# Layer 1's attention: the polynomial exponential of one of three pairs on GpSimd, and another order of the PE work

### What does this kernel compute?

```python
def _L1_attn_ref(x, w_q, w_k, w_v, w_o):
    ...
    B, S, _ = x.shape
    q = (x @ w_q).reshape(B, S, N_HEAD, HEAD_DIM).transpose(0, 2, 1, 3)
    k = (x @ w_k).reshape(B, S, N_KV_HEAD, HEAD_DIM).transpose(0, 2, 1, 3)
    v = (x @ w_v).reshape(B, S, N_KV_HEAD, HEAD_DIM).transpose(0, 2, 1, 3)
    q = _apply_rope(q)
    k = _apply_rope(k)
    k = jnp.repeat(k, N_GROUP, axis=1)
    v = jnp.repeat(v, N_GROUP, axis=1)
    scale = 1.0 / jnp.sqrt(jnp.asarray(HEAD_DIM, dtype=x.dtype))
    scores = jnp.einsum('bhqd,bhkd->bhqk', q, k) * scale
    attn = jax.nn.softmax(scores, axis=-1)
    out = jnp.einsum('bhqk,bhkd->bhqd', attn, v)
    out = out.transpose(0, 2, 1, 3).reshape(B, S, D_MODEL)
    return out @ w_o
```

### What was edited?

Of the three pairs of a window the first has its polynomial computed by GpSimd: VectorE still splits the integer into mantissa and exponent, and GpSimd does four additions of a constant and four products of two tensors, all of 128 x 1024 float32, in place of four VectorE instructions that join an addition and a product. Its result may be used up to nine periods later, where four was the limit; the other pairs keep four. The bits tile has three buffers, the pairs' probabilities three. In TensorE's program the scores of an odd group go ahead of the sums instead of behind them, at most two sets of sums are done in a period except where a window ends, and when a window ends inside a period, the rest of that period's values are put off to the next period. The queries of the window after next are requested ahead of the row-sum transfers. The buffers of the last stage's input move to another scope.

```diff
--- before.py
+++ after.py
@@ -1427,7 +1427,7 @@
 R_NG = len(R_GROUPS)
 R_PERIODS = (R_NG + 1) // 2
 R_DVE = ((0, 1), (3, 4), (6, 7))
-R_LAG = 4
+R_LAG = (9, 4, 4)
 R_LOG2E = 1.4426950408889634
 R_POLY = (37.680594202715774, 23.055844212042253, 12.3100630297816, -0.1567153994302212)
 R_TOP = 127.0 - 6.207299333609429
@@ -1455,25 +1455,28 @@
 
 def r_plan():
 
-    periods = []
     pairs = [[] for _ in R_WINS]
     late = {}
     kept = {}
+    plan = []
+    seen = {}
+    held = []
+    i = 0
+    count = 0
     for m in range(R_PERIODS):
-        ops = []
         last = m == R_PERIODS - 1
-        end = R_KTS if last else 3 * m + 2
-        start = max(3 * m - 1, 0)
-        i = start
+        values = []
 
         def add(n, left, right):
             pairs[n].append((left, right))
-            ops.append(("v", n, len(pairs[n]) - 1))
+            held.append((n, len(pairs[n]) - 1))
+            values.append(held[-1])
 
         for p in sorted(p for p in late if late[p][0] <= m):
-            n = p // len(R_DVE)
-            add(n, *late.pop(p)[1])
-        while i < end:
+            add(p // len(R_DVE), *late.pop(p)[1])
+        end = R_KTS if last else 3 * m + 2
+        closed = False
+        while i < end and (not closed or last):
             n, kt = divmod(i, NT)
             k = r_group_of(i)
             o = 1024 * (i - R_GROUPS[k][0])
@@ -1485,8 +1488,8 @@
                 else:
                     x, d1 = kept.pop(p)
                     add(n, x, right)
-                    done = (NT * n + NT - 1 + 1) // 3
-                    late[p] = (min(m + R_LAG, done), ((-1 - p, 0, kt), d1))
+                    late[p] = (min(m + R_LAG[p % len(R_DVE)], NT * (n + 1) // 3),
+                               ((-1 - p, 0, kt), d1))
             else:
                 add(n, left, right)
             i += 1
@@ -1494,30 +1497,18 @@
                 for p in sorted(late):
                     add(n, *late.pop(p)[1])
                 assert len(pairs[n]) == NT
-                ops.append(("end", n, 0))
-        periods.append(ops)
-    plan = []
-    seen = {}
-    ends = [0] * len(R_WINS)
-    count = 0
-    held = []
-    for m, ops in enumerate(periods):
-        row = []
-        for kind, n, j in ops:
-            if kind == "v":
-                row.append((kind, n, j))
-                held.append((n, j))
-            if kind == "end" or (kind == "v" and (n, j) == ops[-1][1:] and len(held) >= 6):
-                while len(held) >= 2:
-                    (n0, j0), (n1, j1) = held.pop(0), held.pop(0)
-                    assert n0 == n1 and j0 % 2 == 0 and j1 == j0 + 1
-                    row.append(("s", n0, j0))
-                    count += 1
-                    for j2 in (j0, j1):
-                        for loc in pairs[n0][j2]:
-                            seen[loc[0]] = count
-        plan.append(row)
-    assert not held
+                closed = True
+        sums = []
+        while len(held) >= 2 and (closed or len(sums) < 2):
+            (n0, j0), (n1, j1) = held.pop(0), held.pop(0)
+            assert n0 == n1 and j0 % 2 == 0 and j1 == j0 + 1
+            sums.append((n0, j0))
+            count += 1
+            for j2 in (j0, j1):
+                for loc in pairs[n0][j2]:
+                    seen[loc[0]] = count
+        plan.append((values, sums))
+    assert not held and i == R_KTS
     return plan, pairs, seen
 
 
@@ -1559,10 +1550,10 @@
     queries(0)
     queries(1)
     for n in range(len(R_WINS)):
+        if n + 2 < len(R_WINS):
+            queries(n + 2)
         turned(n)
         spread(n)
-        if n + 2 < len(R_WINS):
-            queries(n + 2)
 
 
 def pe_ra(pe, K):
@@ -1571,15 +1562,16 @@
 
     def scores(k):
         i0, cnt = R_GROUPS[k]
+        if (i0 + cnt - 1) % NT < cnt:
+            n = (i0 + cnt - 1) // NT
+            pe.wait_ge(B.s_lq[n % 2], 16 * (n // 2 + 1))
+        if k - 2 in R_SPLIT:
+            pe.wait_ge(B.s_p1, sum(1 for x in R_SPLIT if x <= k - 2))
         if k >= 2:
             pe.wait_ge(B.s_exp, k - 1)
-        if k - 2 in R_SPLIT:
-            pe.wait_ge(B.s_p1, sum(1 for x in R_SPLIT if x <= k - 2))
         for i in range(cnt):
             n, kt = divmod(i0 + i, NT)
             v = R_WINS[n][1]
-            if kt == 0:
-                pe.wait_ge(B.s_lq[n % 2], 16 * (n // 2 + 1))
             for ii in range(2):
                 o = 1024 * i + 512 * ii
                 ins = pe.matmul(B.PS[k % 2][:, o:o + 512],
@@ -1591,7 +1583,7 @@
     def probs(loc):
         k, o, kt = loc
         if k < 0:
-            return B.PD[(-1 - k) % 2][:, o:o + 512]
+            return B.PD[(-1 - k) % 3][:, o:o + 512]
         return B.PT[k % R_NPT][:, o:o + 512]
 
     def values(n, j):
@@ -1600,7 +1592,11 @@
         if j == 0 and n:
             pe.wait_ge(B.s_pav, n)
         if pair[0][0] < 0:
-            pe.wait_ge(B.s_pd, -pair[0][0])
+            p = -1 - pair[0][0]
+            if p % 3 == 0:
+                pe.wait_ge(B.s_pg, p // 3 + 1)
+            else:
+                pe.wait_ge(B.s_pd, 2 * (p // 3) + p % 3)
         for ii in range(2):
             gr = 2 * v + ii
             kt = pair[ii][2]
@@ -1623,27 +1619,26 @@
 
     pe.wait_ge(B.s_c, 1)
     scores(0)
-    for m in range(R_PERIODS):
-        if 2 * m + 1 < R_NG:
-            scores(2 * m + 1)
-        pe.wait_ge(B.s_exp, 2 * m + 1)
+    scores(1)
+    for m, (pairs, quads) in enumerate(R_PLAN):
         if 2 * m + 2 < R_NG:
             scores(2 * m + 2)
         else:
             pe.wait_ge(B.s_exp, R_NG)
-        for kind, n, j in R_PLAN[m]:
-            if kind == "v":
-                values(n, j)
-            else:
-                sums(n, j)
+        for n, j in pairs:
+            values(n, j)
+        if 2 * m + 3 < R_NG:
+            scores(2 * m + 3)
+        for n, j in quads:
+            sums(n, j)
 
 
 def act_ra(a, K):
     B = K.ra
     for k, (i0, cnt) in enumerate(R_GROUPS):
-        a.wait_ge(B.s_s, k + 1)
         if k >= R_NPT:
             a.wait_ge(B.s_sm, R_FREED[k - R_NPT])
+        a.wait_ge(B.s_s, k + 1)
         lo, hi = 0, 1024 * cnt
         if k in R_SPLIT:
             lo, hi = (0, 1536) if R_SPLIT[k][1] else (512, 2048)
@@ -1655,7 +1650,6 @@
     B = K.ra
     c = K.dve
     split = sorted(R_SPLIT)
-    nj = len(R_DVE)
     v.tensor_scalar(B.top[:], K.a1.cb[:], R_LOG2E * 2.0 ** 23, R_TOP * 2.0 ** 23, OP.mult,
                     OP.add).then_inc(*c.up())
     v.memset(B.ones32[:], 1.0).then_inc(B.s_c, 1)
@@ -1665,35 +1659,50 @@
         k = split[x]
         p, half = R_SPLIT[k]
         o, d = (1536, 512) if half else (0, 0)
+        if p % 3 == 0 and p:
+            v.wait_ge(B.s_bg, 2 * (p // 3))
+        elif p >= 3:
+            v.wait_ge(B.s_h, 5 * (2 * (p // 3 - 1) + p % 3 - 1) + 2)
         v.wait_ge(B.s_s, k + 1)
-        if p:
-            v.wait_ge(B.s_h, 5 * (p - 1) + 2)
-        v.tensor_scalar(B.u[:, d:d + 512], B.PS[0][:, o:o + 512], 0.125 * R_LOG2E * 2.0 ** 23,
-                        B.top[:], OP.mult, OP.add).then_inc(B.s_p1, 1)
+        v.tensor_scalar(B.u[p % 3][:, d:d + 512], B.PS[0][:, o:o + 512],
+                        0.125 * R_LOG2E * 2.0 ** 23, B.top[:], OP.mult, OP.add).then_inc(
+            B.s_p1, 1)
 
     def bits(p):
+        q = 2 * (p // 3) + p % 3 - 1
+        u = B.u[p % 3]
         v.wait_ge(B.s_p1, 2 * p + 2)
-        if p:
-            v.wait_ge(B.s_pd, p)
-        v.tensor_scalar(B.mt[:].bitcast(U32), B.u[:], 0x7fffff, 0x3f800000, OP.bitwise_and,
+        if q:
+            v.wait_ge(B.s_pd, q)
+        v.tensor_scalar(B.mt[:].bitcast(U32), u[:], 0x7fffff, 0x3f800000, OP.bitwise_and,
                         OP.bitwise_or).then_inc(B.s_h, 1)
-        v.tensor_scalar(B.ex[:].bitcast(U32), B.u[:], 0x7f800000, None,
+        v.tensor_scalar(B.ex[:].bitcast(U32), u[:], 0x7f800000, None,
                         OP.bitwise_and).then_inc(B.s_h, 1)
-        v.wait_ge(B.s_h, 5 * p + 2)
+        v.wait_ge(B.s_h, 5 * q + 1)
         v.scalar_tensor_tensor(B.wa[:], B.mt[:], R_POLY[3], B.mt[:], OP.add,
                                OP.mult).then_inc(B.s_h, 1)
-        v.wait_ge(B.s_h, 5 * p + 3)
-        v.scalar_tensor_tensor(B.wb[:], B.wa[:], R_POLY[2], B.mt[:], OP.add,
+        v.wait_ge(B.s_h, 5 * q + 3)
+        v.scalar_tensor_tensor(B.wa[:], B.wa[:], R_POLY[2], B.mt[:], OP.add,
                                OP.mult).then_inc(B.s_h, 1)
 
+    def bits_pool(n):
+        v.wait_ge(B.s_p1, 6 * n + 2)
+        if n:
+            v.wait_ge(B.s_pg, n)
+        v.tensor_scalar(B.gm[:].bitcast(U32), B.u[0][:], 0x7fffff, 0x3f800000, OP.bitwise_and,
+                        OP.bitwise_or).then_inc(B.s_bg, 1)
+        v.tensor_scalar(B.ge[:].bitcast(U32), B.u[0][:], 0x7f800000, None,
+                        OP.bitwise_and).then_inc(B.s_bg, 1)
+
     def ends(p):
-        v.wait_ge(B.s_h, 5 * p + 4)
-        v.scalar_tensor_tensor(B.wa[:], B.wb[:], R_POLY[1], B.mt[:], OP.add,
+        q = 2 * (p // 3) + p % 3 - 1
```

(57 more changed lines are left out.)

### What does the profiler show before the change?

The page is one execution under the profiler, slowest core; times in us unless marked ns, Lnnn a source line. Parts: engine busy times, 40 slices in busy tenths (PEclk is TensorE's granted clock), DMA queues, the critical chain, the costliest instruction groups (busy, mean ns, idle before and its releaser), DMA issues.

```text
span 5183.0 us, 83318 instructions; the slowest of 8 cores (5121.9 to 5183.0 us)
## 1 busy us (share of the span) xinstructions
PE 4107.7 (79%) x28068; PEld 1371.7 (26%) x28068; DVE 2922.6 (56%) x3729; ACT 3881.9 (75%) x3302; POOL 355.3 (7%) x402
## 2 busy tenths in 40 slices
PE   7877787877687999986998967777777777777768
PEld 3311111111132333333444422222222222222223
DVE  5641212122247233358773767787787777777773
ACT  4689999999721789954222479999999999999980
POOL 0140000000000000021002300000000000000001
PEclk8766555556677799998999999999999999999999
DMA  4173000000112200045333100000000000000007
GB/s 119 33 96 44 1 1 1 1 1 1 37 53 74 43 16 25 32 135 199 110 111 108 50 26 14 14 14 17 14 14 14 14 14 14 14 14 14 14 13 262
DMA packets 154723, 232.00 MB, mean 45 GB/s; under 512 B 66889, under 2 KB 101706, under 8 KB 152654
## 3 DMA queue, kind: packets, MB, share of 16 engines
q1 hardware_dynamic: 131822, 157.99, 10.3%
q0 software_dynamic: 22496, 68.70, 5.9%
HBM read 178.39 MB, written 83.36 MB: 51 GB/s over the span
## 4 chain that ended last, share of the span: by engine, by line
PE 41%; ACT 33%; issue 14%; DVE 9%; DMA 1%; POOL 1%; ACTq 1%; DVEq 0%; POOLq 0%; SPq 0%
ACT l_PT L1650 18%; ACT l0a_PT L535 14%; PE l0f_PS L945 5%; PE l0f_PAV L959 4%; PE f_PP L785 3%; PE l_PS L1585 3%; PE l_PLH L1273 3%; PE l0q_PQ L223 2%; PE l_PAV L1607 2%; PE fin_PO L1763 2%; PE g_PK L1821 2%; PE g_PV L1848 2%; PE g_PR L1834 2%; PE l_PSM L1618 2%; DVE l_u L1671 2%
## 5 line engine op out<-in xcount | busy, mean ns | idle before, releaser
L1650 ACT ACTIVATE l_PT<-l_PS,bound 128x1536 bf16<-128x1536 f32 (+1 forms) x1365 | 1873.7, 1421 | 170.0 <-PE l_PS L1585 132.1
L1585 PE MATMUL l_PS<-l_qw,l_kT 64*128 64x512 bf16 x4096 | 682.9, 389 | 562.0 <-ACT l_PT L1650 469.1
L535 ACT ACTIVATE l0a_PT<-l0a_PS,bound 128x1024 bf16<-128x1024 f32 (+4 forms) x768 | 1049.4, 1444 | 51.9 <-PE l0a_PS L471 43.9
L471 PE MATMUL l0a_PS<-l0a_qT,l0a_kT 32*128 32x512 bf16 (+3 forms) x2304 | 411.9, 527 | 219.4 <-ACT l0a_PT L535 214.6
L1607 PE MATMUL l_PAV<-l_PT,l_V 128*64 128x512 bf16 x3712 | 550.4, 395 | 15.6 <-DVE l_pavc L1703 15.6
L1007 ACT ACTIVATE l0f_PT<-l0f_PS,bound 128x1536 bf16<-128x1536 f32 (+1 forms) x330 | 481.5, 1503 | 79.4 <-PE l0f_PS L945 76.3
L558 DVE TENSOR_TENSOR l0a_PT<-l0a_PT,l0a_tri 128x256 bf16<-128x256 bf16 x256 | 65.8, 290 | 817.6 <-ACT l0a_PT L535 814.1
L1585 PEld LDWEIGHTS l_PS<-l_qw,l_kT 64*128 64x128 bf16 x4096 | 174.1, 94 | 1023.8 <-issue 1020.6
L1671 DVE TENSOR_SCALAR l_u<-l_PS,l_top 128x512 uint32<-128x512 f32 x384 | 286.8, 747 | 260.1 <-PE l_PS L1585 255.6
L490 PE MATMUL l0a_PAV<-l0a_PT,l0a_V 128*32 128x512 bf16 (+3 forms) x2304 | 314.1, 536 | 19.0 <-DVE l0a_PT L558 17.4
L499 PE MATMUL l0a_PSM<-l0a_PT,l0a_ones 128*32 128x512 bf16 (+3 forms) x2304 | 323.1, 551 | 0.0
(11 more groups left out here) (248 smaller groups left out, 5065.1 us busy)
## 6 DMA issues: line engine op xcount, KB each, us to landing
l0q_x<-x SPq DMA_DIRECT2D x32, 512.0 KB, 3.8
tail_x<-x SPq DMA_DIRECT2D x32, 512.0 KB, 5.2
x<-tail_x SPq DMA_DIRECT2D x32, 512.0 KB, 3.4
g_x<-x SPq DMA_DIRECT2D x32, 512.0 KB, 5.2
a<-g_x POOLq DMA_DIRECT2D x32, 512.0 KB, 4.4
l_bc<-recs SPq DMA_DIRECT2D x128, 128.0 KB, 3.1
fin_x<-a SPq DMA_DIRECT2D x32, 512.0 KB, 5.6
out<-fin_x POOLq DMA_DIRECT2D x32, 512.0 KB, 5.9
```

What stands on the lines that cost most here:

```text
L471: ins = pe.matmul(B.PS[k % 2][:, o + lead:o + 512], A.kT[r:r + 32, T * j + 128 * kt:T * j + 128 * kt + 128], A.qT[r:r + 32, T * j + 512 * ...
L535: a.activation(cols(B.PT[k % 6], cnt, lead), cols(B.PS[k % 2], cnt, lead), AF.Exp, bias=K.a0.cb[:], scale=1.0).then_inc(B.s_exp, 1)
L1585: ins = pe.matmul(B.PS[k % 2][:, o:o + 512], A.kT[v][64 * ii:64 * ii + 64, 128 * kt:128 * kt + 128], B.qw[n % 2][64 * ii:64 * ii + 64, :], ...
L1650: a.activation(B.PT[k % R_NPT][:, lo:hi], B.PS[k % 2][:, lo:hi], AF.Exp, bias=K.a1.cb[:], scale=0.125).then_inc(B.s_exp, 1)
```

### What were the times without the change?

| | before |
|---|---|
| profiled execution, time | 5184.67 us |
| its span on the slowest core | 5183.0 us |
| spans of the eight cores | 5121.9 to 5183.0 us |
| PE, DVE, ACT, POOL busy over the span | 79%, 56%, 75%, 7% |
| busy in 64 us of the stage (4000 to 4064): PE, DVE, ACT, POOL | 47.51, 49.04, 58.53, 3.72 us |
| granted TensorE clock in those 64 us | 0.95 of full speed |

### Faster or slower?

The kernel now needs 3.1% more time.

The change makes the kernel slower. The ratio of its time to that of the kernel before is 1.0313 (95% interval 1.026 to 1.0366); the profiled execution took 5319.13 us. Some executions of either kernel run at a lower granted clock on one die and take some per cent longer; the medians over all runs (5539.03 us after, 5273.03 us before) hold such runs, the ratios do not.

A forecast was written before the change was run, and what follows sets the result against it. ScalarE was taken to bound the stage. From 5184.7 us, 96 us came off for ScalarE's idle time and 25 us were added for stretched VectorE instructions: about 5115 us, 8 times in 10 between 5050 and 5215 us.

The forecast's parts named there:

- the new order gains about 96 us: ScalarE's waits behind sums and at window ends: idle time falls from 2.7 to about 1.2 us a window, 96 us.
- 170.0 us, ScalarE's idle time, is the most the change can give: ScalarE in the stage: its columns stay the same, so its idle time over 64 windows, 170.0 us, caps the gain.
- relieving VectorE of four instructions is off the path: VectorE in each window: it loses four instructions of 1.23 us, which was said to be off the path.
- moving the polynomial to GpSimd costs 25 us: GpSimd beside VectorE: stretched VectorE instructions hold PS[0] back perhaps 0.4 us a window, 25 us in all.
- GpSimd's load: GpSimd in each window: about 9.4 us of products, additions of at most as much, the old product; up to 20 us.
- The stretch: VectorE beside GpSimd: most of eight remaining 1.23 us instructions stretch, as one did to 2.10 us; 5 us or so.
- The path: VectorE has room; only two instructions before a pair's last scores read hold PS[0] back, perhaps 0.4 us a window.
- The way to a slower kernel that was named: GpSimd's chain 3 us too long, TensorE waits at that pair's values: 190 us lost, about 5305 us; no separate chance.

### Why was the prediction wrong?

**The main cause.** The kernel is slower since GpSimd's four products a window, of two 128 x 1024 float32 tensors each, hold up VectorE's instructions beside them by up to 2 us each; those stand ahead of VectorE's read of the scores, TensorE can't write the next scores until that read, and ScalarE, which bounds the stage, starves. With the new order of TensorE's work and all three polynomials on VectorE, four products a window on GpSimd whose result nobody reads made it 5399.54 us; four additions of a constant in their place, which are busy for longer, 5067.18 us; neither, 5026.22 us. The changed kernel took 5319.13 us; with its products replaced by instructions with one input tensor it took 5071.23 us. The products are not all of it: with GpSimd's eight instructions cut to 8 of 1024 columns it took 4955.8 us, and of the 376.4 us of stage between that and the changed kernel about one third, 127.8 us, stays with the one-input instructions.

**That the new order gains about 96 us: right in the sum, and partly by luck.** The new order alone made the kernel 2.4% faster (ratio 0.9763) and the stage 106.8 us shorter. All of the 96 us were to come out of ScalarE's idle time, and that fell by 58.5 us only, from 170.0 to 111.5 us. The other 48.3 us are busy time, which the forecast took as fixed.

**That 170.0 us, ScalarE's idle time, is the most the change can give: wrong, though it decided nothing.** With GpSimd's eight instructions a window cut to 8 of 1024 columns the stage was 2043.7 - 1855.6 = 188.1 us shorter. Busy time is that in which at least one instruction runs, and instructions overlap: 1365 of 1421 ns are 1939.7 us, the page has 1873.7 us busy. With the new order alone 1365 of 1417 ns are 1934.2 us and 1825.4 us are busy. A ScalarE that finds its scores ready begins the next instruction before the last one has ended; idle time alone does not show that gain.

**That relieving VectorE of four instructions is off the path: wrong.** With the new order alone and all three polynomials on VectorE, its read of PS[0] still ended 132.0 us of TensorE's waits between 3100 and 4600 us:

```profile
PE l_PS L1577 <- DVE l_u L1662: 132.0, 127, 1.7
```

The move on top of that order, with GpSimd's work cut to 8 columns, shortened the stage by another 81.3 us.

**That moving the polynomial to GpSimd costs 25 us: the step that failed, by a factor of about twelve.** It cost 295.1 us of stage on top of the new order, and 292.7 us in the old one; the move alone took the kernel to 5428.23 us, 5.5% slower. Three things were in it.
- GpSimd's load. Additions were put at no more than a product of 2.35 us. They take 3.03 to 3.39 us, so GpSimd is busy for 149.76 of 200 us, some 26 us a window where at most 20 were forecast.
- The stretch. The forecast was 5 us a window, over eight VectorE instructions that join an addition and a product. These did lose 5.0 us. But the whole stretch is 8.0 us: the other 3.0 us are four instructions that split bits, one input each, which the forecast left out; 694 and 686 ns became 1638 and 1220 ns. So VectorE's saving of 5.1 us turned into a loss of 2.9 us.
- The path. The forecast said that VectorE has room, and let 0.4 us a window through. VectorE is busy for 157.55 of 200 us, so it does have room on the average; but the read of the scores is in order behind the stretched instructions, and PS[0] is to be written again each period, every 3.3 us on the mean (34.9 us for 10.7 periods). In one such place a 3.20 us instruction in place of 1.23 us left TensorE waiting 2.34 us and ScalarE 2.20 us. On top of the new order the stage grew by 295.1 / 64 = 4.6 us a window.

**The way to a slower kernel that was named: its 5305 us lie near the measured 5319.13 us by luck.** It had GpSimd's chain come too late for TensorE's products with the values. TensorE waited for GpSimd's result once in 1500 us, 1.8 us long; nine periods were enough. With one-input instructions in place of the products GpSimd's chain is nearly as long (22.8 against 23.5 us), and the kernel was 1.4% faster than before.

**TensorE's clock** fell as well, as a consequence: granted 0.88 to 0.91 of full speed in stretches of 200 us of the stage where before had 0.93 to 0.98. In the timeline the four matmuls right behind the 2.34 us wait cover 1.04 us at a granted clock of 0.50, which is 1.2 GHz, and four at 4203.49 us cover 0.61 us at 1.00, which is 2.4 GHz. The kernel with products that nobody reads has the same program for TensorE as the one with the new order alone, and was granted 0.86 to 0.93 in place of 0.94 to 0.99. How much of the loss goes through the clock isn't shown.

The Trainium skill, SBUF — State Buffer, section "Who interferes with whom", says that a VectorE instruction with two inputs in SBUF meets a GpSimd instruction that reads SBUF on a shared interface, as does one in a two-port mode, that whoever issues first keeps it for the whole instruction while the other fully blocks, and that a VectorE instruction with at most one input in SBUF, outside those modes, isn't touched. The traces agree for GpSimd's products (3.20 us for 1.23, ended 1.1 us after the product) and for the read from PSUM (747 ns before, 745 ns after). They don't for GpSimd's additions, as the next section but one shows, and there the measurement decides.

### What carries over to other kernels?

Before work is given to GpSimd, look in the trace for one VectorE instruction that ran beside a GpSimd instruction of the same kind, and charge every VectorE instruction that will meet it with that stretch, the one-input ones on SBUF too. Then ask what stands behind each in VectorE's order: here a busy share of 79% didn't protect the read that releases a PSUM buffer. Products of two tensors are the dear part: 256 of them that nobody reads lengthened the stage by 365.4 us, 256 additions of a constant by 32.5 us, though these take longer on GpSimd. They are not free where many run: with eight one-input instructions a window on GpSimd VectorE's were still 4.3 us longer. And a change of two parts is to be run in its parts: here one was worth 2.4% and the other cost 5.5% when each ran alone.

### What did the runs show of the hardware?

- GpSimd's addition of a constant to 128 x 1024 float32 takes longer (3.07 us) than its product of two such tensors (2.35 us). In the changed kernel, between 3100 and 4600 us:

```profile
L1756 POOL TENSOR_SCALAR l_gw<-l_gm 128x1024 f32<-128x1024 f32 x44 | 134.9, 3067 | 353.2 <-DVE l_gm L1692 353.2
...
L1758 POOL TENSOR_TENSOR l_gw<-l_gw,l_gm 128x1024 f32<-128x1024 f32 x44 | 103.6, 2354 | 6.5
```

- Beside products both engines lose: four products of 2.33 us each took 12.12 us, and VectorE's 0.69 and 1.23 us became up to 2.83 and 3.19 us.
- A GpSimd addition holds VectorE up far less than its span. In the changed kernel a joined instruction ran wholly inside one in 1.21 us, unhindered:

```profile
4198.02 3.02 POOL L1767 TENSOR_SCALAR l_gw<-l_gw 128x1024 f32<-128x1024 f32 x1 [0.16 <-POOL l_gw L1763]
...
4199.77 1.21 DVE L1682 SCALAR_TENSOR_TENSOR l_wa<-l_mt 128x1024 f32<-128x1024 f32 x1
```

  Others lose some of their time; the kernel with additions that nobody reads has, for example:

```profile
4019.09 3.08 POOL L1740 TENSOR_SCALAR l_gw<-l_gm 128x1024 f32<-128x1024 f32 x1 [0.16 <-POOL l_gw L1740]
4019.12 1.56 DVE L1671 TENSOR_SCALAR l_mt<-l_u 128x1024 uint32<-128x1024 uint32 x1 [0.17 <-DVE l_u L1664]
...
4022.32 3.26 POOL L1740 TENSOR_SCALAR l_gw<-l_gm 128x1024 f32<-128x1024 f32 x1 [0.15 <-POOL l_gw L1740]
...
4023.06 1.87 DVE L1679 SCALAR_TENSOR_TENSOR l_wb<-l_wa,l_mt 128x1024 f32<-128x1024 f32 x1
```

  That is 0.87 us and 0.64 us lost, beside additions of 3.08 and 3.26 us. What in the addition holds the other engine for a part of its span stays open.
